# The start of an adjacency kernel: first tile in four transfers, small weights by another queue and multiplied first, identity matmuls ahead, x in three parts

## The chip, the cores and the metric

The kernel runs on one core of a Trainium2 chip. The metric is the device time of one execution in microseconds. Of several runs the median counts.

## What is computed

Two graph layers over 4096 nodes with 64 features each, and a dense 4096 x 4096 float32 matrix `adj` with few non-zero entries (64 MB; it must be read once). Before each layer the node features `x` are normalised and clipped at zero. Cut to what the program's start deals with:

```python
h = relu(layernorm(x))                       # (4096, 64)
# layer 0
hw = h @ W_gat
node_support = (A > 0) @ h                   # sums of h over the edges: "mask products"
edge_support = (softmax(scores(h, A, W_gat, a_gat)) * A) @ hw   # needs A @ h: "tile products"
x = x + d * gru(node_support, h) + d * gru(edge_support, h)     # d: diagonal of adj, A: adj without it
# layer 1
h = relu(layernorm(x))
out = x + w(adj) @ (h @ weight) + bias       # w: halving weights by a non-zero's rank in its row, last 100
```

## The kernel before, in words

`adj` comes as 32 slots of 128 x 4096 numbers, and each slot as two half-tiles of 128 x 2048 (1 MB). There are 64 half-tiles, and SBUF has a ring of four places for them (`tiles`, `RING = 4`). I number the half-tiles from 0. Half-tiles 0 to 3 are loaded ahead of a loop (`for u in range(RING)`, L188), the others in a loop over `it` (L206 to L212), where SyncE waits until TensorE (`tiles_used`) and ScalarE (`signs_kept`) have used the place. Half-tile 4 is the first that the loop issues.

For each half-tile
- VectorE clears the diagonal piece in one of the two halves of a slot (L553, `own_step`);
- ScalarE makes its signs as fp8 (`keep_signs`, L361), 2048 numbers a row;
- TensorE does four matmuls of the float32 half-tile with `h` (`tile_products`; the trace has eight records for them, since float32 goes in two), and then twelve of the fp8 signs with three bf16 parts of `h`, which GpSimd makes in `stage` (`mask_products`). They add up in PSUM over all slots, so TensorE takes half-tiles strictly in order: tile products of n, mask products of n, tile products of n+1. Two matmuls that write different halves of PSUM's rows run side by side.
- VectorE later turns the signs into rank codes (`lane_step`).

The features are normalised in pairs of slots, one pair in each turn of `it`: VectorE's statistics (`stats`, `aggregate`), GpSimd's factors (`factors`), ScalarE's `normed_x`. `x` comes in two transfers: slots 0 and 1 first, the other 30 later (L194). After the 64 half-tiles come scores, softmax, the GRU cells and the second layer; the change touches nothing of them.

Every transfer is issued by SyncE, in the order of the program. The queue holds x (64 KB), half-tile 0, three small weights (`WT`, `a2`, `win`, L192), half-tile 1, the rest of x, the diagonal, half-tiles 2 and 3, four bias vectors (L197), six gate weights (L203), three more (L205), and then the loop. The small weights are multiplied with each other on TensorE after half-tile 0's mask products (`small_w`), VectorE copies the products out (L569 and L570, `small_w_out`), and TensorE's tile products of half-tile 1 wait for the copies, because half-tile 1 starts PSUM bank 7 anew, where the products lie:

```python
if n == 1:
    pe.wait_ge(small_w_out, 4)
```

TensorE starts only when all 19 constants that GpSimd makes are there (`pe.wait_ge(consts, N_CONST)`). In the trace SyncE is SP, TensorE PE, VectorE DVE, ScalarE ACT and GpSimd POOL. `win`, `WT` and `a2` lie in rows of `signs` that aren't in use yet, so the trace calls them signs.

Of the kernel before, what the change touches and what calls it, by code (L numbers as in the profile page):

```python
# [55 lines left out]
WIE, WHE, GAT, WHN = (n * G for n in range(4))  # L56

def fast_layers(nc, outer, run_flag, run_ready, stored, adj, adj_diag, x, WT, a2, wie, wie_neg, whe, win, whn, bie, bhe, bin_, bhn, w1, b1, out):
    assert MAX_NEIGH + 1 < FLAG - 1
    with ExitStack() as ctx:  # L60
# [3 lines left out]
        def sem(name):  # L64
            return outer.enter_context(nc.semaphore(name))
# [84 lines left out]
        x_loaded = [sem(f"x_loaded{c}") for c in range(2)]  # L150
# [29 lines left out]
        def chunk(c):  # L180
            return slice(c * BANK, (c + 1) * BANK)
# [4 lines left out]
        def _(sp):  # L186
            sp.dma_start(xs[:, 0:2, :], x[:, 0:2, :]).then_inc(x_loaded[0], 16)
            for u in range(RING):  # L188
                sp.dma_start(tiles[:, u * TW:(u + 1) * TW], adj[:, u * TW:(u + 1) * TW]).then_inc(tile_loaded[u], 16)
                if u == 0:  # L190
                    for dst, src in ((wt_s, WT), (a2_s, a2), (win_s, win)):
                        sp.dma_start(dst, src).then_inc(w_loaded, 16)  # L192
                if u == 1:
                    sp.dma_start(xs[:, 2:S, :], x[:, 2:S, :]).then_inc(x_loaded[1], 16)  # L194
                    sp.dma_start(diag[:, :], adj_diag).then_inc(diag_loaded, 16)
            for rows, at, b in ((slice(0, F), 0, bie), (slice(0, F), 3, bhe), (slice(F, P), 0, bin_), (slice(F, P), 3, bhn)):
                sp.dma_start(cell_b[rows, at:at + 3], b.rearrange("(c p) -> p c", p=F),  # L197
                             allow_slow_non_contiguous=True).then_inc(bias_loaded, 16)
# [143 lines left out]
        def _(act):  # L342


            act.wait_ge(consts, N_CONST)
# [9 lines left out]
            def keep_signs(it):  # L355
                for u in range(RING):
                    k, half = divmod(u, 2)
                    act.wait_ge(tile_loaded[u], it * 16 + 16)
                    if half == it // (S // 4):
                        act.wait_ge(own_step, it * 2 + (k + 1))  # L360
                    act.activation(signs[:, it * (2 * N) + u * TW:it * (2 * N) + (u + 1) * TW].bitcast(FP8),  # L361
                                   tiles[:, u * TW:(u + 1) * TW], ACT.Sign,
                                   accum_out=sign_sum[:, it * RING + u:it * RING + u + 1], saturate=False)\
                        .then_inc(signs_kept, 1)
                    if u == 2 and it < S // 2 - 1:
                        normed_x(it + 1)
# [109 lines left out]
        def _(dve):  # L476
# [68 lines left out]
            def keep_marks(it):  # L545
                last = it == S // 2 - 1
                for u in range(RING):
                    k, half = divmod(u, 2)
                    slot = it * 2 + k
                    if half == own_of(slot):  # L550
                        dve.wait_ge(tile_loaded[u], it * 16 + 16)
                        own = slice(slot % 2 * N + slot * P, slot % 2 * N + (slot + 1) * P)
                        dve.tensor_tensor(tiles[:, own], tiles[:, own], offdiag[:, :], ALU.mult).then_inc(own_step, 1)  # L553
                    if u == 1 and not last:
                        if it == 0:
                            dve.wait_ge(x_loaded[1], 16)
                        dve.wait_ge(prep, it * 4 + 4)
                        stats(it + 1)
# [7 lines left out]
                    if it == 0 and u == 1:  # L566
                        dve.wait_ge(small_w, 1)
                        for f in (0, F):
                            dve.tensor_copy(cell_w[f:f + F, GAT:GAT + G], ps[0:F, 7, 0:G]).then_inc(small_w_out, 1)  # L569
                            dve.tensor_copy(score_w[f:f + F, f // 32:f // 32 + 2], ps[0:F, 7, G:G + 2]).then_inc(small_w_out, 1)  # L570
                        dve.wait_ge(diag_loaded, 16)
                        dve.tensor_scalar(nz_d, diag[:, :], 0.0, -1.0, ALU.not_equal, ALU.mult).then_inc(own_marked, 1)
                        dve.wait_ge(own_marked, 1)
                        dve.tensor_scalar(own_mark[:, :], nz_d, -float(FLAG - 1), None, ALU.mult).then_inc(own_marked, 1)
                        dve.wait_ge(own_marked, 2)
# [7 lines left out]
            dve.memset(room_pairs, LANE * 257).then_inc(room_clear, 1)  # L583
            dve.wait_ge(consts, N_CONST)
            dve.wait_ge(room_clear, 1)
# [178 lines left out]
        def _(pe):  # L764
# [3 lines left out]
            pe.wait_ge(consts, N_CONST)  # L768

            def tile_products(n):  # L770
# [4 lines left out]
                pe.wait_ge(tile_loaded[u], 16 * (n // RING) + 16)  # L775
# [6 lines left out]
                for q in (2 * half, 2 * half + 1):  # L782
                    for c in range(2):
                        at = u * TW + (2 * (q % 2) + c) * BANK
                        last = mm(ps[c * F:(c + 1) * F, Q + q, :], h[:, slot, :], tiles[:, at:at + BANK], slot == 0)
# [15 lines left out]

            for n in range(2 * S - 2):
                tile_products(n)
                mask_products(n)
                if n == 0:


                    pe.wait_ge(w_loaded, 16 * 3)
                    mm(ps[0:F, 7, 0:G], wt_s, win_s, True, True)
                    mm(ps[0:F, 7, G:G + 2], wt_s, a2_s, True, True).then_inc(small_w, 1)  # L810

# [1268 lines left out]
```

## Time and profile before

| | us |
|---|---|
| median of 3 runs | 367.58 |
| the three runs | 365.94, 367.58, 368.14 |
| profiled execution, its own time | 366.77 |
| its span, first to last instruction | 364.0 |
| PE busy | 333.7 |
| DVE busy | 270.6 |
| ACT busy | 257.2 |
| POOL busy | 195.7 |

The span runs from the first instruction to the last; times in the trace count from its start. Busy times of engines overlap. A matmul's end is modelled, so a busy PE isn't PE at its peak.

### The profile page before, as it was taken

The numbers are of one execution on the slowest core, as the hardware profiler recorded it, in microseconds if no ns is written. First come the engines' busy times: TensorE is split into PE (matmuls) and PEld (weight loads), VectorE is DVE, ScalarE is ACT, GpSimd is POOL, SyncE is SP. The second block draws the span as 40 slices with busy tenths as digits, with TensorE's granted clock in tenths as the row PEclk, the third lists the DMA queues.
The fourth block names the chain that finished last, engine by engine and source line by source line (L and its number), as shares of the span: only waits on it lengthen the run. The fifth ranks groups of instructions, "written<-read, shape, count | busy, mean of one in ns | idle before, by whom it ended". The sixth has DMA issues, their size and how long they took to land.

```text
span 364.0 us, 7517 instructions
## 1 busy us (share of the span) xinstructions
PE 333.7 (92%) x2732; PEld 178.7 (49%) x2734; DVE 270.6 (74%) x629; ACT 257.2 (71%) x256; POOL 195.7 (54%) x378
## 2 busy tenths in 40 slices
PE   1899999999999999999999995679999999998890
PEld 0445455555544445554445574345555545544460
DVE  3357877777777777777776867979999999997331
ACT  4557876867678676767676859728898898989400
POOL 6133644364436343544352000389997999999950
PEclk9999999999999999999999999889999999999996
DMA  7989999999999999999995050020020000000003
GB/s 273 345 327 411 397 369 349 348 349 349 349 349 347 350 348 350 346 348 346 349 350 213 0 119 0 0 59 2 3 59 2 2 2 1 3 2 0 2 13 111
DMA packets 13400, 72.28 MB, mean 199 GB/s; under 512 B 2928, under 2 KB 3504, under 8 KB 5168
## 3 DMA queue, kind: packets, MB, share of 16 engines
q1 hardware_dynamic: 13360, 71.76, 54.1%
q8 instruction: 24, 0.39, 0.4%
q14 instruction: 16, 0.13, 0.1%
HBM read 68.60 MB, written 1.05 MB: 191 GB/s over the span
## 4 chain that ended last, share of the span: by engine, by line
PE 63%; POOL 18%; SPq 4%; issue 4%; DVE 3%; ACT 3%; DMA 2%; POOLq 0%; ACTq 0%
PE ps L766 63%; POOL rs_nm L313 3%; POOL h_s L317 2%; POOL stage_b L330 2%; SPq L203 2%; POOL stage_b L328 2%; POOL stage_b L324 2%; POOL rs_nm L311 2%; POOL rest L326 2%; DMA tiles<-in_adj 2%; POOL h_s L314 1%; POOL h_s L319 1%; POOL rs_nm L316 1%; DVE signs L612 1%; ACT counts L411 1%
## 5 line engine op out<-in xcount | busy, mean ns | idle before, releaser
L361 ACT ACTIVATE signs<-tiles 128x2048 fp8e4<-128x2048 f32 x64 | 121.8, 1904 | 48.3 <-DVE tiles L553 44.8
L766 PE MATMUL ps<-signs,stage_b 128*64 128x512 fp8e4 (+1 forms) x1092 | 133.3, 382 | 0.5 <-POOL stage_b L330 0.3
L766 PE MATMUL ps<-tiles,h 128*64 128x512 f32 x512 | 123.9, 600 | 8.4 <-DVE tiles L553 7.4
L766 PEld LDWEIGHTS ps<-signs,stage_b 128*64 128x64 bf16 x1092 | 72.1, 111 | 73.9 <-issue 35.9
L766 PEld LDWEIGHTS ps<-tiles,h 128*64 128x64 f32 x512 | 43.0, 138 | 50.8 <-issue 43.5
L277 POOL TENSOR_TENSOR stage_b<-h,ones 128x64 bf16<-128x64 f32 x32 | 17.2, 538 | 80.5 <-PE ps L766 78.7
L502 DVE TENSOR_SCALAR signs<-signs 128x1024 uint16<-128x1024 uint16 x64 | 27.2, 425 | 40.5 <-PE ps L766 40.5
L517 DVE TENSOR_TENSOR signs<-room_t,signs 128x1024 uint16<-128x1024 uint16 x64 | 46.8, 731 | 0.0
L612 DVE TENSOR_TENSOR signs<-room_t,signs 128x1024 uint16<-128x1024 uint16 x64 | 46.0, 764 | 0.7 <-ACT room_t L397 0.7
L411 ACT ACTIVATE signs<-signs,flag_off 128x2048 int16<-128x2048 uint8 x20 | 39.5, 1994 | 6.8 <-PE ps L766 4.7
L766 PE MATMUL ps<-counts,stage_b 128*64 128x512 bf16 x228 | 27.9, 394 | 6.0 <-issue 6.0
L411 ACT ACTIVATE counts<-signs,flag_off 128x2048 int16<-128x2048 uint8 x14 | 27.6, 1993 | 7.5 <-PE ps L766 7.5
L521 DVE TENSOR_SCALAR room_t<-signs 128x1024 uint16<-128x1024 uint16 x64 | 30.1, 470 | 0.1
L506 DVE TENSOR_SCALAR signs<-signs 128x1024 uint16<-128x1024 uint16 x64 | 29.9, 467 | 0.1
L311 POOL TENSOR_TENSOR rs_nm<-mean_var,consts_t 128x2 f32<-128x2 f32 x16 | 8.8, 550 | 38.5 <-DVE mean_var L700 38.5
L411 ACT ACTIVATE h<-signs,flag_off 128x2048 int16<-128x2048 uint8 x13 | 25.7, 1992 | 2.1 <-PE ps L766 2.1
L766 PE MATMUL ps<-h,stage_b 128*64 128x512 bf16 x216 | 25.2, 380 | 1.1 <-POOL stage_b L330 1.1
L766 PE MATMUL ps<-tiles,cell_w 64*64 64x256 f32 x384 | 24.1, 396 | 1.6 <-ACT tiles L417 1.6
L766 PEld LDWEIGHTS ps<-counts,stage_b 128*64 128x64 bf16 x228 | 13.3, 114 | 18.5 <-issue 8.2
L352 ACT ACTIVATE h<-xs,rs_nm 128x64 f32<-128x64 f32 x32 | 12.3, 432 | 11.5 <-POOL rs_nm L265 11.5
L279 POOL TENSOR_TENSOR rest<-h,stage_b 128x64 f32<-128x64 f32 x32 | 18.7, 585 | 2.5
L313 POOL TENSOR_TENSOR rs_nm<-rs_nm,consts_t 128x2 f32<-128x2 f32 x16 | 19.3, 1206 | 1.3
(122 smaller groups left out, 378.8 us busy)
## 6 DMA issues: line engine op xcount, KB each, us to landing
tiles<-in_adj SPq DMA_DIRECT2D x64, 1024.0 KB, 4.9
tiles<-tiles SPq DMA_DIRECT2D x16, 128.0 KB, 2.4
out<-xs SPq DMA_DIRECT2D x4, 256.0 KB, 2.1
xs<-in_x SPq DMA_DIRECT2D x1, 960.0 KB, 8.4
cell_w<-in_wie SPq DMA_DIRECT2D x2, 48.0 KB, 7.3
cell_w<-in_whe SPq DMA_DIRECT2D x2, 48.0 KB, 5.9
cell_w<-in_whn SPq DMA_DIRECT2D x2, 48.0 KB, 5.5
xs<-in_x SPq DMA_DIRECT2D x1, 64.0 KB, 2.0
```

The lines of the kernel that those rows point to most:

```text
L277: pool.tensor_tensor(hi, hs, ones[:, 0:F], ALU.mult).then_inc(staged, 1)
L279: pool.tensor_tensor(rest[:, 0:F], hs, hi, ALU.subtract).then_inc(staged, 1)
L311: pool.tensor_tensor(rs, var, c_eps, ALU.add).then_inc(gru_p, 1)
L313: pool.tensor_tensor(rs, rs, c_half, ALU.pow).then_inc(gru_p, 1)
L361: act.activation(signs[:, it * (2 * N) + u * TW:it * (2 * N) + (u + 1) * TW].bitcast(FP8), tiles[:, u * TW:(u + 1) * TW], ACT.Sign, accum_ ...
L411: act.activation(places[n % DEPTH], codes[:, half_at(n) * TW:(half_at(n) + 1) * TW], ACT.Relu, bias=flag_off[:, :], scale=float(UNIT)).the ...
L502: dve.tensor_scalar(half_of(n), half_of(n), ONE_BITS * 257, None, ALU.bitwise_and).then_inc(stripped, 1)
L506: dve.tensor_scalar(half_of(n), half_of(n), TO_MARK, None, ALU.mult).then_inc(marked, 1)
L517: dve.tensor_tensor(half_of(n), room_of(half), half_of(n), ALU.add).then_inc(lane_coded, 1)
L521: dve.tensor_scalar(room_of(half), half_of(n), (FLAG - 1) * 257, None, ALU.bitwise_and)\
L612: dve.tensor_tensor(half, room_pairs[:, v * (TW // 2):(v + 1) * (TW // 2)], half, ALU.add).then_inc(coded, 1)
L766: return pe.matmul(dst, lhsT, rhs, start=start, stop=stop, skip_group_check=True)
```

## The change

The diff cut to its core (waits that follow the new semaphores in the same way are left out):

```diff
@@ block.sync
             sp.dma_start(xs[:, 0:2, :], x[:, 0:2, :]).then_inc(x_loaded[0], 16)
-            for u in range(RING):
+            for q in range(Q):
+                sp.dma_start(tiles[:, chunk(q)], adj[:, chunk(q)]).then_inc(piece_loaded[q], 16)
+            for u in range(1, RING):
                 sp.dma_start(tiles[:, u * TW:(u + 1) * TW], adj[:, u * TW:(u + 1) * TW]).then_inc(tile_loaded[u], 16)
-                if u == 0:
-                    for dst, src in ((wt_s, WT), (a2_s, a2), (win_s, win)):
-                        sp.dma_start(dst, src).then_inc(w_loaded, 16)
                 if u == 1:
-                    sp.dma_start(xs[:, 2:S, :], x[:, 2:S, :]).then_inc(x_loaded[1], 16)
+                    sp.dma_start(xs[:, 2:8, :], x[:, 2:8, :]).then_inc(x_loaded[1], 16)
                     sp.dma_start(diag[:, :], adj_diag).then_inc(diag_loaded, 16)
+            sp.dma_start(xs[:, 8:S, :], x[:, 8:S, :]).then_inc(x_loaded[2], 16)
@@ block.scalar
+            for dst, src in ((wt_s, WT), (a2_s, a2), (win_s, win)):
+                act.dma_start(dst, src).then_inc(w_loaded, 16)
             act.wait_ge(consts, N_CONST)
@@ keep_signs
-                    act.wait_ge(tile_loaded[u], it * 16 + 16)
+                    if it == 0 and u == 0:
+                        for q in range(Q):
+                            act.wait_ge(piece_loaded[q], 16)
+                    else:
+                        act.wait_ge(tile_loaded[u], it * 16 + (0 if u == 0 else 16))
@@ keep_marks
+                    if it == 0 and u == 0:
+                        dve.wait_ge(small_w, 1)
+                        for f in (0, F):
+                            dve.tensor_copy(cell_w[f:f + F, GAT:GAT + G], ps[0:F, 7, 0:G]).then_inc(small_w_out, 1)
+                            dve.tensor_copy(score_w[f:f + F, f // 32:f // 32 + 2], ps[0:F, 7, G:G + 2]).then_inc(small_w_out, 1)
+                        dve.memset(room_pairs, LANE * 257).then_inc(room_clear, 1)
+                        dve.wait_ge(room_clear, 1)
                     if u == 1 and not last:
                         if it == 0:
                             dve.wait_ge(x_loaded[1], 16)
+                        if it == 3:
+                            dve.wait_ge(x_loaded[2], 16)
@@ block.tensor
-            pe.wait_ge(consts, N_CONST)
@@ tile_products
+                        if n == 0:
+                            pe.wait_ge(piece_loaded[2 * q + c], 16)
@@ block.tensor
+            pe.wait_ge(consts, N_CONST - 3)
+            for n in range(WARM):
+                mm(ps[:, 6, 0:P], ident[:, :], ident[:, :], True, True)
+            pe.wait_ge(w_loaded, 16 * 3)
+            mm(ps[0:F, 7, 0:G], wt_s, win_s, True, True)
+            mm(ps[0:F, 7, G:G + 2], wt_s, a2_s, True, True).then_inc(small_w, 1)
```

`WARM` is 6, `Q` is 4, and `chunk(q)` is 512 columns. Half-tile 0 comes in four transfers of 128 x 512 with a semaphore each. The small weights are issued by ScalarE and multiplied ahead of half-tile 0. TensorE starts when `ident` is made and does six 128 x 128 matmuls on it. `x` comes as slots 0 and 1, slots 2 to 7, and slots 8 to 31 behind half-tile 3.

The two orders below are SP's queue from its first transfer, before the change and after it (the size of a transfer is that of its target; half-tiles are 128x2048).

```order
L187 DMA xs<-in_x 128x128
L189 DMA tiles<-in_adj 128x2048
L192 DMA signs<-in_WT 64x64
L192 DMA signs<-in_a 64x2
L192 DMA signs<-in_win 64x192
L189 DMA tiles<-in_adj 128x2048
L194 DMA xs<-in_x 128x1920
L195 DMA diag<-in_adj_diag 128x32
L189 DMA tiles<-in_adj 128x2048 x2
L197 DMA cell_b<-in_bie 64x3x1
```

After the change:

```order
L189 DMA xs<-in_x 128x128
L191 DMA tiles<-in_adj 128x512 x4
L193 DMA tiles<-in_adj 128x2048
L195 DMA xs<-in_x 128x384
L196 DMA diag<-in_adj_diag 128x32
L193 DMA tiles<-in_adj 128x2048 x2
L197 DMA xs<-in_x 128x1536
L199 DMA cell_b<-in_bie 64x3x1
```

The small weights are gone from this queue, and the large part of x has moved from ahead of half-tile 2 to behind half-tile 3. Biases, gate weights and the loop follow in both as they did.

PE's queue at its start, before the change, with the semaphores each row waits for:

```order
L766 MATMUL ps<-tiles,h 64x512 [waits tile_loaded0,own_step,h_ready,consts]
L766 MATMUL ps<-tiles,h 64x512 x3
L766 MATMUL ps<-signs,stage_b 64x512 [waits signs_kept,staged]
L766 MATMUL ps<-signs,stage_b 64x512 x11
L766 MATMUL ps<-signs 64x192 [waits w_loaded]
L766 MATMUL ps<-signs 64x2
L766 MATMUL ps<-tiles,h 64x512 [waits small_w_out,tile_loaded1]
```

PE's queue at its start after the change:

```order
L780 MATMUL ps<-ident 128x128 [waits consts]
L780 MATMUL ps<-ident 128x128 x5
L780 MATMUL ps<-signs 64x192 [waits w_loaded]
L780 MATMUL ps<-signs 64x2
L780 MATMUL ps<-tiles,h 64x512 [waits piece_loaded0,own_step,h_ready]
L780 MATMUL ps<-tiles,h 64x512 [waits piece_loaded1]
L780 MATMUL ps<-tiles,h 64x512 [waits piece_loaded2]
L780 MATMUL ps<-tiles,h 64x512 [waits piece_loaded3]
L780 MATMUL ps<-signs,stage_b 64x512 [waits signs_kept,staged]
L780 MATMUL ps<-signs,stage_b 64x512 x11
L780 MATMUL ps<-tiles,h 64x512 [waits small_w_out,tile_loaded1]
```

The products of the small weights stand ahead of half-tile 0 behind six new matmuls, and each of its four tile products waits for its own part.

DVE's queue at its start after the change; before it, the memset of room_t stood ahead of the first L564 row (then L553), and the four copies stood behind the second pair of BN_AGGR:

```order
L500 BN_AGGR mean_var<-moments 128x2 x2
L564 TENSOR_TENSOR tiles<-tiles,offdiag 128x128 [waits piece_loaded0,consts]
L568 COPY cell_w<-ps 64x192 [waits small_w]
L569 COPY score_w<-ps 64x2
L568 COPY cell_w<-ps 64x192
L569 COPY score_w<-ps 64x2
L570 MEMSET room_t 128x2048
L496 BN_STATS moments<-xs 128x6 [waits prep,x_loaded1,room_clear]
```

The copies moved ahead of the statistics of the second pair of slots, and the memset moved behind the copies.

## Rows read from the trace of the kernel before

**Rows 1.** The page, part 1: busy us of each engine, share of the span, instructions.
```profile
PE 333.7 (92%) x2732; PEld 178.7 (49%) x2734; DVE 270.6 (74%) x629; ACT 257.2 (71%) x256; POOL 195.7 (54%) x378
```

**Rows 2.** Timeline of PE, 7 to 28: start, length, instructions, idle time before and its releaser.
```profile
7.37 3.68 PE L766 MATMUL ps<-tiles,h 128*64 128x512 f32 x8 [7.37 <-DVE tiles L553]
10.81 2.63 PE L766 MATMUL ps<-signs,stage_b 128*64 128x512 fp8e4 x12
13.37 0.60 PE L766 MATMUL ps<-signs 64*64 64x192 f32 x4
15.02 1.94 PE L766 MATMUL ps<-tiles,h 128*64 128x512 f32 x8 [1.05 <-DVE score_w L570]
...
24.26 1.94 PE L766 MATMUL ps<-tiles,h 128*64 128x512 f32 x8
26.35 1.49 PE L766 MATMUL ps<-signs,stage_b 128*64 128x512 fp8e4 x12 [0.16 <-ACT signs L361]
```

**Rows 3.** The chain that ended last, whole span, pieces in order: start, length, what.
```profile
18.25 5.54 DMA tiles<-in_adj
...
26.35 181.05 PE ps L766 x1208
```

**Rows 4.** Timeline of SP's queue, the first 20 us (length is SP's own time).
```profile
1.71 0.57 SPq L192 DMA_DIRECT2D signs<-in_WT  x1
...
9.03 1.58 SPq L203 DMA_DIRECT2D cell_w<-in_wie  x1
...
11.29 1.47 SPq L203 DMA_DIRECT2D cell_w<-in_whn  x1
12.81 1.80 SPq L203 DMA_DIRECT2D cell_w<-in_wie  x1
...
18.25 20.84 SPq L211 DMA_DIRECT2D tiles<-in_adj  x9
```

**Rows 5.** Windows: length, busy us by engine, granted clock, DMA share, GB/s.
```profile
2.00:4.00 2.00, 0.00 (x0) 0.00 (x0) 0.77 (x6) 0.28 (x2) 1.60 (x7) 1.00 0.90 268
...
9.00:15.30 6.30, 5.25 (x24) 2.22 (x22) 1.80 (x10) 2.33 (x4) 1.28 (x4) 1.00 1.02 419
15.30:20.30 5.00, 5.00 (x34) 2.43 (x32) 3.22 (x9) 4.58 (x6) 1.03 (x3) 1.00 0.62 132
```

**Rows 6.** DMA totals from 0 to 10.61 and from 0 to 14.61.
```profile
DMA packets 815, 3.12 MB, mean 294 GB/s; under 512 B 251, under 2 KB 443, under 8 KB 558
...
DMA packets 1170, 4.83 MB, mean 330 GB/s; under 512 B 399, under 2 KB 591, under 8 KB 719
```

**Rows 7.** Timeline of ACT, POOL and DVE, single pieces of the first 20 us.
```profile
0.79 1.28 ACT L346 ACT_TABLE_LOAD   x1 [0.79 <-PEq L2070]
...
2.01 0.29 POOL L242 TENSOR_SCALAR_AFFINE_SELECT ident<-ident 128x128 f32<-128x128 f32 x1
...
3.82 1.76 DVE L583 MEMSET room_t<- 128x2048 uint16 x1 [0.38 <-issue]
...
5.11 0.77 ACT L352 ACTIVATE h<-xs,rs_nm 128x64 f32<-128x64 f32 x2 [1.51 <-POOL rs_nm L265]
...
12.62 0.35 DVE L488 BATCH_NORM_STATS2 moments<-xs 128x6 f32<-128x64 f32 x2 [5.40 <-DMA xs<-in_x]
...
18.32 1.91 ACT L361 ACTIVATE signs<-tiles 128x2048 fp8e4<-128x2048 f32 x1
```

**Rows 8.** DMA issues: queue, number, KB, median us from issue to landing.
```profile
signs<-in_win SPq DMA_DIRECT2D x1, 48.0 KB, 4.2
```

**Rows 9.** Timeline of PE, 227 to 247.
```profile
227.60 1.47 PE L766 MATMUL ps<-both,dd_t 128*128 128x64 f32 x8 [2.99 <-DVE dd_t L677]
228.99 4.08 PE L766 MATMUL ps<-tiles,cell_w 64*64 64x256 f32 x48
...
244.17 2.82 PE L766 MATMUL ps<-tiles,cell_w 64*64 64x256 f32 x48
```

**Rows 10.** Windows: the stretch after that gap.
```profile
228.00:232.00 4.00, 4.00 (x39) 2.70 (x42) 3.93 (x8) 1.95 (x2) 0.00 (x0) 0.57 0.00 0
```

More of the change, by code:

```diff
@@ L56 @@
 WIE, WHE, GAT, WHN = (n * G for n in range(4))
+WARM = 6
 def fast_layers(nc, outer, run_flag, run_ready, stored, adj, adj_diag, x, WT, a2, wie, wie_neg, whe, win, whn, bie, bhe, bin_, bhn, w1, b1, out):
@@ L149, in fast_layers @@
          stripped, restored, counted, own_marked) = map(sem, names)
-        x_loaded = [sem(f"x_loaded{c}") for c in range(2)]
+        x_loaded = [sem(f"x_loaded{c}") for c in range(3)]
+        piece_loaded = [sem(f"piece_loaded{c}") for c in range(Q)]
         states_loaded = [sem(f"states_loaded{n}") for n in range(2)]
@@ L550, in keep_marks @@
                     if half == own_of(slot):
-                        dve.wait_ge(tile_loaded[u], it * 16 + 16)
+                        if it == 0 and u == 0:
+                            dve.wait_ge(piece_loaded[0], 16)
+                        else:
+                            dve.wait_ge(tile_loaded[u], it * 16 + (0 if u == 0 else 16))
                         own = slice(slot % 2 * N + slot * P, slot % 2 * N + (slot + 1) * P)
                         dve.tensor_tensor(tiles[:, own], tiles[:, own], offdiag[:, :], ALU.mult).then_inc(own_step, 1)
+                    if it == 0 and u == 0:
+                        dve.wait_ge(small_w, 1)
[4 more added lines that the diff above has]
+                        dve.wait_ge(room_clear, 1)
                     if u == 1 and not last:
@@ L566, in keep_marks @@
                     if it == 0 and u == 1:
[L567 to L570, printed above, removed]
                         dve.wait_ge(diag_loaded, 16)
@@ L582, in _ @@
             aggregate()
-            dve.memset(room_pairs, LANE * 257).then_inc(room_clear, 1)
             dve.wait_ge(consts, N_CONST)
-            dve.wait_ge(room_clear, 1)
             for it in range(S // 2):
@@ L774, in tile_products @@
                     pe.wait_ge(h_ready, slot + 1)
-                pe.wait_ge(tile_loaded[u], 16 * (n // RING) + 16)
+                if n:
+                    pe.wait_ge(tile_loaded[u], 16 * (n // RING) + (0 if u == 0 else 16))
                 if half == slot // (S // 2):
@@ L804, in _ @@
                 mask_products(n)
[L805 to L810, printed above, removed]
             for n in (2 * S - 2, 2 * S - 1):
```

## The prediction

> **What bounds the kernel now.** First the page: PE is busy 333.7 of 364.0 us [rows 1], so a gain must come out of PE's stream. The timeline of PE [rows 2] shows how that stream starts. Nothing runs before 7.37. Half-tile 0 goes at half rate: its eight matmul records take 3.68 us, those of half-tile 1 take 1.94; its twelve mask records take 2.63, later ones 1.49. The profile gives a granted clock of 1.00 for these stretches [rows 5], yet equal work takes twice as long, so I read the lower of the two levels (1.2 GHz against 2.4 GHz) off the durations. The small weights' product follows at 13.37, and PE idles 1.05 us until 15.02 for the copies of it. After 26.35 the chain has 1208 matmul records in 181.05 us [rows 3]; at 20 to a half-tile that is 3.00 us each. The obvious reading is that what lies before 15.02 is start-up, of which up to 5 us can go.
>
> The chain of waits [rows 3] warns against it. It doesn't run through PE's first matmuls. It comes down SP's own queue to the issue at 18.25 of half-tile 4, the first of the loop at L206, from there through 5.54 us of transfer to 23.79, through ScalarE's signs (the releaser in [rows 2]) to PE at 26.35, and then stays on PE. PE waits only 0.16 us there, because two things arrive together: PE ends half-tile 3 at about 15.02 + 9.0 = 24.0, and half-tile 4 is there at 23.8. A PE that starts earlier meets this transfer and waits for it. So the question is what the change does to half-tile 4's arrival.
>
> **What holds half-tile 4.** SP issues 23 transfers before it. A small one normally takes SP 0.57 us, but three of the six of L203 take 1.58, 1.47 and 1.80 [rows 4]: together 3.1 us more. DMA is full then, at 419 GB/s from 9.00 to 15.30 [rows 5]. Counting packets says why SP is slow. A transfer of 128 rows is 128 packets and 16 for the semaphore; one of 64 rows makes 80; a bias vector of 64 x 3 single numbers makes 208. By the ends of the first and the last of the long issues SP has issued 2160 and 2400 packets by this count, and 815 and 1170 have moved [rows 6]: 1345 and 1230 are open. My reading is that SP is held once some 1230 to 1350 packets are open. Afterwards DMA runs dry, 132 GB/s from 15.30 to 20.30 [rows 5], and that hole lies just ahead of half-tile 4.
>
> **The change part by part.**
> *The tile in four parts.* SP issues four transfers of 2 KB rows for one of 8 KB rows. Three more issues at 0.57 or less are at most 1.8 us with their gaps. Their data: no load with 2 KB rows is in the trace. One bound is the 419 GB/s of whole tiles, the other the 268 GB/s of 2.00 to 4.00, which hold the 512 B rows of x and the start [rows 5]; below nothing it can't go, since DMA is full. For 1.05 MB that is 2.5 or 3.9 us, a loss of 0 to 1.4. I take 0.3: 2 KB lies nearer to the large rows, as the 512 B stretch holds the start as well.
> The Trainium skill, DMA: Bandwidth & Descriptors, section Bandwidth, says to batch transfers to at least 1 MiB, and its fit of 2.0 us fixed plus the bytes, an estimate by that page, would make four parts one after another 6 us dearer than one whole. In the trace an issue doesn't wait for the transfer ahead of it, so I give that sum no weight.
>
> *Small weights on ScalarE's queue.* Their three issues, each like the 0.57 at 1.71, leave SP, 1.8 us with gaps: this pays for the parts. For x there is one more issue, against some tenths for which the tile's issues are shorter than 0.57, so the biases are issued when they are now. On ScalarE they stand ahead of the table load of 1.28 us; 0.8 + 1.8 + 1.3 makes 3.9, and the first normalisation waits for POOL until 5.11 [rows 7]. They cost nothing; without that cover it would be 1.8 us. Issued by 2.1, the last is there at 6.3 if it takes its 4.2 us of now [rows 8], which was behind a whole tile; sooner otherwise.
>
> *Products first, six matmuls on the identity.* These start when POOL has made ident, 2.3 [rows 7]. They are 128 columns wide where a record of 512 takes about 0.46 at half rate for half of the array (3.68 over eight), so some 2.6 us and done near 4.9, beside nothing that matters. The products end at 5.5 to 6.9, and half-tile 0 starts at 5.6 (h is ready about then [rows 7]) to 6.9, not 7.37. DVE's memset of 1.76 us moves behind the copies, into the wait of 5.40 us for x [rows 7]. The stretch from 13.37 to 15.02 goes: 1.65 us. Half-tile 0 takes 3.44 + 2.56 at half rate (7.37 to 10.81 to 13.37); so its masks end at 12.0 to 12.9, or near 10.8 if the clock is up earlier. With 3.0 for each of half-tiles 1 to 3 PE is through them at 19.8 to 21.9, not 24.0.
>
> *x in three parts.* 0.79 MB go behind half-tile 3. At 419 GB/s half-tiles 2 and 3 land 1.9 us sooner, and ScalarE took half-tile 3 at 18.32 without a wait [rows 7], so it is there by 16.4; the middle part of x lands near 10.5, where DVE now gets it at 12.62. None of these holds PE. But the last part of x now stands ahead of biases and weights.
>
> *Half-tile 4.* The bytes ahead of it are the same. Of packets SP's queue gets 432 more for the parts and 144 more for x, and 240 fewer for the small weights. The 432 are gone by 8 us. At 14.61, with 4.83 MB moved, SP has now issued four of the six weights. After the change, with the same bytes moved, about 100 packets of the last x and 832 of biases are open; 1230 leave room for 298 of weights, which is 3.7 of them. So SP is held as long as now, and issues half-tile 4 at 18.2 to 18.7; it lands at 23.8 to 24.3.
>
> **The sum.** Arrival of half-tile 4: no gain (bounds: 3.1 us earlier if nothing held SP, 1.9 later if parts are slow and SP is held longer). Against it stands PE's clock. PE will idle from about 20.5 to 24.2, 3 to 4 us. Where it idled 2.99 us in this trace, the next 48 matmul records of 64x256 took 4.08 us where later 48 take 2.82 [rows 9], which is 1.26 more, and the granted clock from 228 to 232 was 0.57 [rows 10]. I add 1.26, less 0.16 that half-tile 4's masks wait anyway: +1.1. PE is the bound for 181 us after it, so this reaches the end. The profiled execution took 366.77 us (span 364.0 and 2.77 around it), 0.81 under the median of 367.58. The sum is 367.9 on its time and 368.7 on the median; I put the time midway, 368.3.
> The Trainium skill, TensorE: Matmul & The Clock Gate, Part 1, has the low clock as the default that activity lifts, and under HAM oscillation a wait for DMA that lowers it again. The trace agrees with the second in the gap of 2.99 us. By the first the identity matmuls would be worth up to 3 us, the half rate of half-tile 0; I find that spent in the wait.
>
> **Rivals.** (a) **Forecast**, 0.38: the lead is swallowed at half-tile 4 and the clock falls. +1.1, with bounds 0.5 and 1.9 where part or more of the stretch is at the low level.
> (b) **Swallowed, clock stays up**, 0.20: the idle time of 1.05 us didn't slow the matmuls after it [rows 2], and other waits may split the gap. -0.2 to +0.5, about 367.3.
> (c) **Supply comes earlier**, 0.30: SP may be freed by the landing of whole large transfers; the first and second long issues end at 10.61 and 12.76, close to when tile 1 and x land now, and these land earlier after the change. SP gains 1 to 2 us, half-tile 4 with it, and the gap in PE gets too short for the clock. -1 to -2.5, about 365.5; with no hold at all -3.3.
> (d) **Half-tile 4 later**, 0.12, the slow side: 2 KB rows at the lower rate put all behind them up to 1.4 us back, and the packets of the last x hold SP by one issue more. It decides from 0.5 us of delay on; with the fallen clock +2 to +3.5, about 370.
> The change might also not do what it says: ScalarE's issues could slip behind the table load. In the order of instructions they stand ahead, and even behind it only the products move, by 1.3, ahead of the same wait. That has no chance of its own.
>
> **How the numbers follow.** One per cent (3.7 us) is about what a measurement of this kernel can tell from no change. Faster needs the far tail of (c) or a surprise in the start: 0.06. Slower needs the far tail of (d): 0.06. Same: 0.88. The range holds (a), (b) and nearly all of (c) and (d): 364.8 to 370.3.
>
> **What would show it.** Right: PE busy from 2.3, its first tile product near 6, no wait for copies; the loop's first tile issue still near 18.3, with three or more long issues of weights; PE's longest early wait, 3 to 4 us, just before half-tile 4; tile products behind it at 3 us or more in place of 1.94; then PE unbroken for 181 us. Wrong: the loop's first issue moves by over 1 us, or PE stays at full rate behind the gap, or half-tiles 1 to 3 wait for data so that no lead forms.

## The result and the profile after

The changed kernel takes 369.74 us (median of 8 runs, 369.15 to 370.83), the kernel before 367.31 (8 runs): ratio 1.0063, 95% interval 1.0044 to 1.0082. It is slower by about 2.4 us, clearly more than its runs scatter and less than one per cent. The forecast was 368.3 with a range of 364.8 to 370.3. The profiled execution took 369.70 us, its span is 368.0; before it was 366.77 and 364.0.

The span grew by more than the time. What lies around the span, the time less the span, is 1.70 to 2.33 us in the eight runs of the changed kernel; in the profiled execution before it was 2.77, and in the 86 runs of the kernel before that stand beside the experiments it is 2.86 to 4.14, in the median 3.4 to 3.7. So about 1.7 us of the loss inside the span are hidden in the time. e7 and e11 below show that this comes with the identity matmuls. What happens in that time no trace here shows, since a trace begins and ends with the span.

The timeline of PE in the changed kernel answers to [rows 2]:

```profile
2.36 2.93 PE L780 MATMUL ps<-ident 128*128 128x128 f32 x12 [2.36 <-POOL ident L244]
6.19 1.01 PE L780 MATMUL ps<-signs 64*64 64x192 f32 x4 [0.91 <-DMA signs<-in_win]
7.13 3.59 PE L780 MATMUL ps<-tiles,h 128*64 128x512 f32 x8
10.78 1.49 PE L780 MATMUL ps<-signs,stage_b 128*64 128x512 fp8e4 x12
...
20.09 1.49 PE L780 MATMUL ps<-signs,stage_b 128*64 128x512 fp8e4 x12
25.83 3.68 PE L780 MATMUL ps<-tiles,h 128*64 128x512 f32 x8 [4.25 <-DVE tiles L564]
29.27 2.33 PE L780 MATMUL ps<-signs,stage_b 128*64 128x512 fp8e4 x12
31.41 1.90 PE L780 MATMUL ps<-tiles,h 128*64 128x512 f32 x8
```

The lead is there: half-tile 0's masks go at full rate at 10.78, and PE is through half-tile 3 at 21.6 in place of 24.3. Then PE waits 4.25 us, its longest early wait, and half-tile 4's tile products take 3.68 us in place of 1.94, its masks 2.33 in place of 1.49. Half-tile 4 is done at 31.41, where half-tile 5 begins; before it was 26.35 + 1.29 = 27.64.

The chain of waits, whose two pieces answer to [rows 3]:

```profile
19.27 6.09 DMA tiles<-in_adj
25.83 185.33 PE ps L780 x1216
```

Half-tile 4 lands at 25.36, not at 23.79. From 25.83 on PE carries the chain without a break, so nothing is given back. SP's queue answers to [rows 4]:

```profile
5.82 1.35 SPq L193
...
11.36 1.89 SPq L205
13.29 1.71 SPq L205
19.27 6.09 DMA tiles<-in_adj
```

These are SP's pieces in the same chain. Two weight issues are long where there were three, but half-tile 3's issue has become long too (1.35), and the loop's first issue comes at 19.27, 1.02 later.

The prediction's count of open packets can be redone here. At the ends of the two long weight issues SP has issued 2576 and 2656 packets by its rule, and 1303 and 1407 of its queue have moved: 1273 and 1249 are open, within the forecast's 1230 to 1350. At the end of half-tile 3's long issue it is only 1440 - 733 = 707. So that one has another cause, which stays open; the same issue took 0.54 to 0.63 us in e3, e4 and e10, whose queues are the same up to there.

The windows of the changed kernel, to be read against [rows 5] and [rows 10]:

```profile
4.00:9.00 5.00, 4.09 (x17) 2.54 (x17) 1.53 (x6) 1.30 (x4) 3.46 (x11) 1.00 0.94 296
9.00:15.30 6.30, 6.24 (x40) 2.62 (x38) 2.95 (x10) 4.00 (x5) 1.28 (x4) 1.00 1.02 399
15.30:20.30 5.00, 4.91 (x30) 2.01 (x28) 2.30 (x6) 4.19 (x6) 0.00 (x0) 1.00 0.94 242
20.30:24.00 3.70, 1.28 (x12) 0.56 (x8) 0.00 (x0) 0.00 (x0) 2.54 (x9) 1.00 0.85 238
24.00:36.00 12.00, 10.17 (x48) 4.21 (x50) 7.97 (x23) 8.65 (x10) 2.46 (x6) 0.72 1.00 401
```

The kernel before moved this in its stretch 4 to 9:

```profile
4.00:9.00 5.00, 1.63 (x4) 0.59 (x6) 2.03 (x2) 2.45 (x3) 3.37 (x11) 1.00 1.01 380
```

While the four parts pass, DMA gives 296 GB/s where it gave 380. This is the lowest of nine profiles with the parts; the others give 313 to 336 in this stretch, and four more profiles with the whole tile (e1, e6, e9, e11) 368 to 405. From 24 to 36 the granted clock is 0.72: both losses stand in these rows, the supply's and the clock's.

### The profile page after: what moved, and what is told of

Its sections match the earlier page's. It is cut to its first block, busy times and chain, and to the rows that moved or that the text cites. A ratio compares the mean times of both kernels' runs of the same rounds, so it can differ in the third digit from the quotient of the medians.

```text
span 368.0 us, 7546 instructions
## 1 busy us (share of the span) xinstructions
PE 338.7 (92%) x2744; PEld 174.8 (48%) x2746; DVE 270.8 (74%) x629; ACT 257.3 (70%) x256; POOL 194.5 (53%) x378
## 4 chain that ended last, share of the span: by engine, by line
PE 63%; POOL 18%; SPq 5%; issue 4%; DVE 3%; ACT 3%; DMA 2%; POOLq 0%; ACTq 0%
PE ps L780 63%; POOL rs_nm L315 3%; POOL h_s L319 2%; POOL stage_b L332 2%; POOL stage_b L330 2%; POOL stage_b L326 2%; DMA tiles<-in_adj 2%; POOL rs_nm L313 2%; SPq L205 2%; POOL rest L328 2%; POOL h_s L316 1%; POOL h_s L321 1%; POOL rs_nm L318 1%; DVE signs L626 1%; ACT counts L419 1%
## 5 line engine op out<-in xcount | busy, mean ns | idle before, releaser
L780 PEld LDWEIGHTS ps<-signs,stage_b 128*64 128x64 bf16 x1092 | 67.7, 110 | 79.1 <-issue 38.8
L780 PEld LDWEIGHTS ps<-tiles,h 128*64 128x64 f32 x512 | 40.6, 139 | 50.2 <-issue 41.2
L419 ACT ACTIVATE h<-signs,flag_off 128x2048 int16<-128x2048 uint8 x13 | 25.7, 1991 | 2.1 <-PE ps L780 2.1
L315 POOL TENSOR_TENSOR rs_nm<-rs_nm,consts_t 128x2 f32<-128x2 f32 x16 | 19.3, 1206 | 1.3
## 6 DMA issues: line engine op xcount, KB each, us to landing
xs<-in_x SPq DMA_DIRECT2D x1, 768.0 KB, 12.6
```

What stands on the lines that cost most here:

```text
L315: pool.tensor_tensor(rs, rs, c_half, ALU.pow).then_inc(gru_p, 1)
L419: act.activation(places[n % DEPTH], codes[:, half_at(n) * TW:(half_at(n) + 1) * TW], ACT.Relu, bias=flag_off[:, :], scale=float(UNIT)).the ...
L780: return pe.matmul(dst, lhsT, rhs, start=start, stop=stop, skip_group_check=True)
```

## The experiments

Each ran in five rounds beside the kernel before on the same chip, 6 to 12 executions each. The medians of the kernel before were 368.84, 367.81 and 368.43 in the three groups of four (e1 to e4, e5 to e8, e9 to e12), so ratios are compared and not times. The median span is given as its difference from that of the kernel before in the same group, and the granted clock as the median over all runs of the mean in a run; the kernel before has 0.975 to 0.977 there. Landings of half-tile 4 and the end of its masks are from one profile each.

| kernel | ratio to the kernel before | median span, us | granted clock | half-tile 4 lands | its masks end |
|---|---|---|---|---|---|
| before | 1 | 0 | 0.975 to 0.977 | 23.79 | 27.64 |
| changed | 1.0063 (1.0044 to 1.0082) | +4.0 (to the profile before) | 0.970 | 25.36 | 31.41 |
| e8 changed, again | 1.0071 (1.0048 to 1.0093) | +3.9 | 0.969 | 25.72 | 30.69 |
| e1 whole tile | 0.9976 (0.9948 to 1.0004) | +1.0 | 0.975 | 23.5 | 27.34 |
| e2 x in two | 0.9983 (0.9956 to 1.001) | +0.7 | 0.976 | 25.13 | 28.97 |
| e3 biases late | 0.998 (0.9954 to 1.0006) | +0.8 | 0.972 | 24.17 | 29.18 |
| e4 gap filled | 1.0069 (1.0039 to 1.0098) | +3.8 | 0.976 | 27.32 | 31.17 |
| e10 gap filled, again | 1.0035 (1.001 to 1.006) | +3.1 | 0.978 | 25.7 | 29.53 |
| e5 all late | 0.9907 (0.9874 to 0.9939) | -2.4 | 0.977 | 21.43 | 25.28 |
| e12 all late, again | 0.9884 (0.9842 to 0.9925) | -2.6 | 0.975 | 21.0 | 25.44 |
| e6 before, all late | 0.9963 (0.9939 to 0.9987) | -0.8 | 0.976 | 19.3 | 25.66 |
| e7 late, no identity | 0.9959 (0.9936 to 0.9981) | -1.4 | 0.975 | 21.0 | 24.81 |
| e9 late, whole tile | 0.997 (0.9944 to 0.9996) | +0.4 | 0.976 | 20.0 | 26.98 |
| e11 identity alone | 0.9957 (0.9923 to 0.9992) | +1.4 | 0.970 | 19.6 | 27.34 |

Two things stand in the columns in the middle. Around the span there are 1.7 to 1.9 us (medians) in every kernel with identity matmuls, and 3.4 to 3.7 in the three without (before, e6, e7). And the granted clock over all runs is 0.969 to 0.972 in the kernels whose profile shows low-rate products behind a wait (changed, e8, e3, e11) and 0.975 to 0.978 in all others: the clock's fall is not a matter of single profiles.

**e1: half-tile 0 in one transfer again.**

```diff
-            for q in range(Q):
-                sp.dma_start(tiles[:, chunk(q)], adj[:, chunk(q)]).then_inc(piece_loaded[q], 16)
+            sp.dma_start(tiles[:, 0:TW], adj[:, 0:TW]).then_inc(piece_loaded[0], 16)
```

(The waits of ScalarE and TensorE for the parts become waits for the one transfer.)

> The changed kernel with half-tile 0 loaded in one transfer again; all else of the change stays. My theory: the four parts of 2 KB rows moved slowly (0.81 MB from 5.0 to 8.0... in the changed kernel some 300 GB/s where the kernel before has 380) and cost everything behind them about 1.2 us, so the loop's first issue goes from 19.27 back to about 18.2 and half-tile 4 lands near 24.2 in place of 25.36. PE still waits over 2.9 us before it and its clock still falls. Time: about 1.1 us under the changed kernel, near 368.6, still above the kernel before. Rival (the split is free, the later part of x alone holds SP): half-tile 4 stays at 25.4 and the time at 369.7.

The ratio is 0.009 lower than the changed kernel's, 3.2 us: more than expected, and for a second reason that was not foreseen. PE's timeline:

```profile
2.36 2.93 PE L778 MATMUL ps<-ident 128*128 128x128 f32 x12 [2.36 <-POOL ident L243]
8.73 1.01 PE L778 MATMUL ps<-signs 64*64 64x192 f32 x4 [3.44 <-DMA signs<-in_win]
9.67 3.68 PE L778 MATMUL ps<-tiles,h 128*64 128x512 f32 x8
...
23.97 1.91 PE L778 MATMUL ps<-tiles,h 128*64 128x512 f32 x8
26.04 1.49 PE L778 MATMUL ps<-signs,stage_b 128*64 128x512 fp8e4 x12 [0.16 <-ACT signs L367]
```

The loop's first issue is back at 18.09 and half-tile 4 lands at 23.5, so in these profiles the parts did cost supply 1.2 us of issue and 1.9 of landing, as the theory has it. But the small weights now land only at 8.7: beside a transfer of 8 KB rows they come through later than beside 2 KB rows. PE starts half-tile 0 at 9.67, the lead is gone, and with it the gap and the low clock after it. The lead itself was what made the clock fall. The expectation of 1.1 us missed this.

**e2: x in two transfers again.**

```diff
-                    sp.dma_start(xs[:, 2:8, :], x[:, 2:8, :]).then_inc(x_loaded[1], 16)
+                    sp.dma_start(xs[:, 2:S, :], x[:, 2:S, :]).then_inc(x_loaded[1], 16)
...
-            sp.dma_start(xs[:, 8:S, :], x[:, 8:S, :]).then_inc(x_loaded[2], 16)
```

(VectorE's wait for the third part goes with it.)

> The changed kernel with x in two transfers as before (the large one between half-tile 1 and the diagonal). Theory: the last part of x costs SP one issue (0.5 us) and keeps 144 packets open; without it the loop's first issue comes 0.3 to 0.6 us earlier, but half-tiles 2 and 3 land 1.9 us later, which takes from PE's lead (it is through half-tile 3 at 21.4 now) without changing the end, as long as half-tile 4 comes last. The gap in PE gets shorter by 1 to 2 us, to 2 to 3 us, so the clock may stay up. Time: 0.4 under the changed kernel if the clock still falls (369.3), 2.4 under it if it doesn't (367.3). Rival (the order of x has nothing to do with it): 369.7 and a gap of 4.2 us.

```profile
16.85 1.94 PE L777 MATMUL ps<-tiles,h 128*64 128x512 f32 x8 [1.53 <-DVE tiles L563]
...
25.59 1.94 PE L777 MATMUL ps<-tiles,h 128*64 128x512 f32 x8 [2.14 <-DVE tiles L563]
27.68 1.49 PE L777 MATMUL ps<-signs,stage_b 128*64 128x512 fp8e4 x12 [0.16 <-ACT signs L368]
28.97 1.91 PE L777 MATMUL ps<-tiles,h 128*64 128x512 f32 x8
```

This comes nearest to changing the clock alone. Half-tile 4 lands at 25.13, 0.2 to 0.6 us ahead of the two profiles of the changed kernel. The idle time is the same kind of wait, but it comes in two pieces, 1.53 us before half-tile 2 and 2.14 before half-tile 4, and the products behind either take 1.94. From landing to the end of the masks it is 3.84 us, as before the change (3.85), where the changed kernel needs 6.05 in one profile and 4.97 in the other (e8). So the fallen clock costs 1.1 to 2.2 us. The ratio is 0.008 to 0.009 lower, 2.9 to 3.2 us, as expected for a clock that stays up; that is 0.5 us or more beyond what the two profiles show at half-tile 4, and the rest stays open. So the late part of x, which hurried half-tiles 2 and 3 that nobody was waiting for last, did harm by collecting PE's idle time in one piece.

**e3: biases behind the loop.** GpSimd's sum of them moves behind its last stage.

```diff
-            for rows, at, b in ((slice(0, F), 0, bie), ...
-                sp.dma_start(cell_b[rows, at:at + 3], b.rearrange("(c p) -> p c", p=F),
...
             with sp.Fori(1, S // 2) as it:
...
+            for rows, at, b in ((slice(0, F), 0, bie), ...
+                sp.dma_start(cell_b[rows, at:at + 3], b.rearrange("(c p) -> p c", p=F),
```

> The changed kernel with the four bias vectors (3 KB in 832 packets of 4 bytes and their semaphores) issued after the loop over half-tiles, and GpSimd's sum of them moved behind its last stage. Theory of open packets: SP isn't held any more (832 fewer of 1250 open), issues half-tile 4 at about 13.5 to 14.5, as soon as nine weights are issued; it lands behind the last part of x near 20 to 21, PE hardly waits, its clock stays up. Time: 4 to 5 us under the changed kernel, near 365, and 2 to 3 under the kernel before. Rival (SP is freed by the landing of whole large transfers, whatever the number of packets): the long issues of weights stay, the loop's first issue moves only by the four issues saved, 2.7 us, to 16.6, half-tile 4 lands at 22.5 or so, PE waits about 1.5 us; time near 366.3.

SP's queue has no long weight issue left, though of the bytes ahead of it only 3 KB have gone. Its last rows before the loop, and the windows of this kernel:

```profile
9.26 0.60 SPq L202 DMA_DIRECT2D cell_w<-in_whe  x1
9.89 0.70 SPq L202 DMA_DIRECT2D cell_w<-in_whn  x1
...
13.07 15.49 SPq L210 DMA_DIRECT2D tiles<-in_adj  x5
```

```profile
14.00:16.00 2.00, 2.00 (x16) 0.89 (x14) 1.57 (x5) 1.25 (x1) 0.00 (x0) 1.00 1.02 429
16.00:18.00 2.00, 1.87 (x15) 0.75 (x13) 1.46 (x4) 2.00 (x5) 0.69 (x2) 1.00 1.05 298
18.00:20.00 2.00, 2.00 (x14) 0.88 (x12) 0.00 (x0) 1.31 (x2) 0.61 (x2) 1.00 1.13 221
20.00:22.00 2.00, 1.39 (x14) 0.61 (x10) 0.00 (x0) 0.00 (x0) 0.45 (x2) 1.00 0.96 306
```

Half of the theory holds: removing 832 tiny packets ends SP's hold, and the loop's first issue comes at 13.07, against 16.6 by the rival. By the prediction's count 1067 packets are open then, below the 1230 at which SP was held. The same count gives 1298 and 1253 at the ends of the long issues of e1, 1259 in e4, and 1334 in e2, where a bias issue is the long one: the hold goes with the open packets, whatever transfer is next. The other half of the theory fell. Half-tile 4 took 11.10 us to land, at 24.17, PE waited 3.24 us and its clock fell; the time is 3.1 us under the changed kernel's instead of 4 to 5. From 18 to 22 the DMA engines are busy all the while (share 0.96 to 1.13) and move 221 to 306 GB/s, while 0.36 MB of weights in rows of 768 and 256 bytes stand in their queue; e5 shows that it is these. SP's hold had hidden a second hold in the same place.

**e4 and e10: the gap filled.** 76 matmuls that add zeros, between half-tiles 3 and 4 on PE. They leave the sums in PSUM as they are. GpSimd clears the zeros as one more constant, so PE starts at 2.50 instead of 2.36.

```diff
             for n in range(2 * S - 2):
+                if n == 4:
+                    for k in range(76):
+                        mm(ps[:, 3, 0:P], zeros, zeros)
                 tile_products(n)
```

> The changed kernel with 76 matmuls of 128x128 zeros, which add nothing to PSUM, between half-tile 3's mask products and half-tile 4's tile products: 76 x 0.056 = 4.3 us at full rate, so they end as half-tile 4 lands. Nothing of supply changes. Theory: 2.2 us of the loss are PE's lower clock after the gap (tile products 3.68 in place of 1.91, masks 2.33 in place of 1.49, less what masks wait for signs anyway). With the gap filled they go at full rate and the time falls by 1.5 to 2.2 us, to about 367.9; half-tile 4's landing at 25.4 keeps the rest. Rival (all of the loss is supply): the time stays at 369.7 or rises, by the matmuls that reach over the landing.

> e4_gap_filled once more. There half-tile 4 landed at 27.3, in the two profiles of the changed kernel at 25.4 and 25.7. If the zero matmuls delay nothing, this profile lands between 25.3 and 26.5, PE takes half-tile 4 at the full rate and the end of its masks is near 30; if they delay transfers, it lands at 27 or later again and the ratio stays at 1.007.

```profile
21.16 4.42 PE L781 MATMUL ps<-signs 128*128 128x128 bf16 x76
26.14 1.94 PE L781 MATMUL ps<-tiles,h 128*64 128x512 f32 x8 [0.57 <-DVE tiles L565]
28.24 1.49 PE L781 MATMUL ps<-signs,stage_b 128*64 128x512 fp8e4 x12 [0.16 <-ACT signs L370]
```

```profile
201.45 0.29 DVE L565 TENSOR_TENSOR tiles<-tiles,offdiag 128x128 f32<-128x128 f32 x1 [1.33 <-DMA tiles<-in_adj]
201.83 1.91 ACT L370 ACTIVATE signs<-tiles 128x2048 fp8e4<-128x2048 f32 x1 [0.81 <-DVE tiles L565]
```

This is e10. With the gap filled the products behind it take 1.94 and half-tile 4 ends 3.8 us after its landing, in both runs. e10's landing at 25.7 shows that the zeros need not delay it; the 27.32 of e4 may be scatter. The expectation of 1.5 to 2.2 us was missed in e4, whose ratio is that of the changed kernel; e10 is 1.0 to 1.3 us better, with intervals that overlap. Part of the difference goes at the end: both profiles show a wait of 0.8 to 1.2 us for ScalarE's signs near 204 that the changed kernel hasn't. The last two lines above lead back to the transfer: VectorE waited 1.33 us for that half-tile to land (0.92 in e4), and ScalarE for VectorE. So PE, which comes earlier, meets a transfer that doesn't.

**e8: the changed kernel again.**

> The changed kernel again, beside the others on one chip. Expected 1.006 of the kernel before, the loop's first issue at 19.3, half-tile 4 landing between 24.5 and 27 (it was 25.4, and 27.3 with the gap filled), which shows how much of the difference between single profiles is scatter of this landing. If it lands at 25.4 again, the 27.3 of the filled gap was no accident and matmuls on zeros delay transfers.

```profile
6.68 1.94 PE L780 MATMUL ps<-tiles,h 128*64 128x512 f32 x8
9.62 1.49 PE L780 MATMUL ps<-signs,stage_b 128*64 128x512 fp8e4 x12 [1.00 <-ACT signs L369]
...
26.19 3.39 PE L780 MATMUL ps<-tiles,h 128*64 128x512 f32 x8 [4.86 <-DVE tiles L564]
```

Here the clock was up in time for half-tile 0: its tile products take 1.94. That made PE wait 4.86 us instead of 4.25. What happens in half-tile 0 is worth nothing in this kernel. Half-tile 4's tile products take 3.39, but its masks are back at 1.48: 30.69 - 25.72 = 4.97 us from landing to the end, 1.1 more than before the change and half of what the first profile shows.

**e5 and e12: biases and all gate and output weights behind the loop.** The nine issues of L205 and L207 follow the biases of e3, and the loop stands ahead of both.

> The changed kernel with the biases and all nine gate and output weights issued after the loop over half-tiles, where they are needed 15 us later at the earliest; GpSimd's sum of biases behind its last stage. e3_biases_late took SP's hold away and half-tile 4 still landed at 24.17, because 0.37 MB of 768-byte and 256-byte rows stood ahead of it and the DMA engines gave 221 GB/s from 18 to 20 at a full busy share. Theory now: it is these small rows in the queue, more than SP's hold, that keep half-tile 4. Without them it is issued when half-tile 0 is used (10.8), follows the last part of x and lands near 20; PE, through half-tile 3 at 21.4, doesn't wait and its clock stays up, so half-tile 4 ends at 24.4 in place of 31.41 (27.64 in the kernel before). Time: 6 to 7 us under the changed kernel, 3 under the kernel before, ratio to it about 0.991. Rival (HBM and DMA can't deliver earlier whatever the order; the bytes ahead decide): landing at 23 or later, a gap of 2 us, ratio 0.998 or above.

> e5_all_late again beside the three others: ratio 0.991, half-tile 1 at 12.1 to 12.6, no wait of PE over 0.3 us between half-tile 0's masks and the end of the 64 half-tiles.

The chain of e5, and two of its windows:

```profile
11.07 10.36 DMA tiles<-in_adj
23.98 181.05 PE ps L780 x1208
```

```profile
18.00:20.00 2.00, 2.00 (x16) 0.92 (x14) 0.00 (x0) 1.61 (x2) 0.91 (x3) 1.00 1.05 441
20.00:22.00 2.00, 1.88 (x18) 0.77 (x14) 0.55 (x3) 0.16 (x1) 0.15 (x1) 1.00 0.98 410
```

The hole is gone: 441 and 410 GB/s where e3 had 221 and 306. Half-tile 4 lands at 21.4, later than the 20 expected but just as PE comes to it, and well ahead of the rival's 23; the unbroken stretch of PE starts at 23.98 instead of 25.83. Ratios 0.9907 and 0.9884: 3.4 and 4.3 us under the kernel before, 6 to 7 under the changed one. This version beats both. e12 had no wait of PE, as expected, but its half-tile 1 began at 13.40 instead of 12.1 to 12.6: the small weights landed at 6.81, and half-tile 0's masks took 2.31.

Moving GpSimd's sum isn't what helps here. In the changed kernel GpSimd waited for the biases until 20.77, and even so half-tile 4's bf16 parts were ready near 22.4, ahead of the 23.98 at which e5 takes them.

**e6: the kernel before with the same removal.**

> The kernel before with the same removal of biases and weights to behind the loop. Half-tile 4 lands near 19, but PE ends half-tile 3 only at 24.0, so the supply gains nothing there except the 0.4 us that half-tile 4 and its masks wait now: ratio 0.999. Rival (the small rows also slow PE's stream elsewhere, or the start isn't PE's): 0.995 or below. With e5_all_late this gives the worth of the change's lead where supply isn't in its way: 2.7 us (0.992 of this kernel).

0.9963, more than the 0.4 us expected. In its profile half-tile 0's masks take 1.55 us in place of 2.63, so the clock rose earlier in that execution. The loop issues half-tile 4 at 10.88 and it lands at 19.3, 4.4 us before PE needs it. Against it e5 and e12 are better by 2.1 to 2.9 us (0.9907 or 0.9884 against 0.9963). But some 1.7 us of this lie around the span. Inside it the change's lead, with supply out of the way, is worth 1.6 to 1.8 us by the median spans.

**e7: e5 without the identity matmuls** (`WARM = 0`).

> e5_all_late without the six identity matmuls (WARM = 0). They raised the clock at about 10.7 instead of 13.3 after the first PE work at 2.36. Without them PE starts at 6.1 with the small products and half-tile 0's masks and perhaps half of half-tile 1's tile products go at the lower rate: 1.3 to 2 us later than e5_all_late, all of it kept because supply isn't in the way; ratio to the kernel before 0.995 to 0.997. Rival (the identity matmuls are worth nothing, the clock comes up by the small products and half-tile 0 alone): equal to e5_all_late.

The ratio is 0.9959 against 0.9907 and 0.9884, as expected in size: `WARM` is the only edit, so the identity matmuls earn 1.9 to 2.8 us. But they earn it in another place than expected. Around the span e7 has 3.65 us, e5 and e12 1.74 and 1.73: 1.9 us of the difference. Inside the span 1.0 to 1.2 us are left by the medians. The profile of e7 shows half-tile 0's masks at 2.10 us in place of 1.74, yet half-tile 4's masks end at 24.81, before e5's 25.28; the rest of its span (364.8 to 361.8) lies behind the 64 half-tiles, and it is the longest of e7's twelve runs, whose median span is 362.9.

**e9: e5 with half-tile 0 whole.**

> e5_all_late with half-tile 0 in one transfer. It asks what the four parts are worth once nothing small stands ahead of half-tile 4. With the whole tile (e1_whole_tile) the small weights landed only at 8.7 and PE began half-tile 0 at 9.67 in place of 7.1, but the clock was up from its masks on and half-tile 1 came at 14.93 against 12.1. Theory: the parts let the small weights through and are worth that lead now: this kernel is about 2.4 us slower than e5_all_late, ratio to the kernel before 0.997. Rival (the parts' slow data cost more than they give): faster than e5_all_late.

```profile
9.11 1.01 PE L778 MATMUL ps<-signs 64*64 64x192 f32 x4 [3.82 <-DMA signs<-in_win]
10.05 3.68 PE L778 MATMUL ps<-tiles,h 128*64 128x512 f32 x8
```

0.997, as expected: with supply out of the way the four parts are worth some 2.3 to 3.2 us, since they let the small weights through at 6.2 to 6.9 instead of 9.1. Both sides have the identity matmuls, so next to none of this lies around the span (1.85 and 1.73 us). The parts that cost supply in the changed kernel pay here.

**e11: identity matmuls alone** on e6, ten of them; TensorE starts at `ident`, as in the changed kernel.

> e6_before_all_late (the kernel before, biases and weights behind the loop) with ten identity matmuls ahead of half-tile 0 and nothing else of the change. They run from 2.36 to about 7.0, so the clock is up for half-tile 0: its tile products take 1.9 in place of 3.7, its masks wait for ScalarE's signs at 9.1, and half-tile 1 starts near 12.2 in place of 13.6. Theory: 1.4 us under e6_before_all_late, ratio to the kernel before 0.992 to 0.993, which would be as good as e5_all_late with fewer parts. Rival (the clock doesn't come up sooner): equal to e6_before_all_late, 0.996.

```profile
2.36 4.64 PE L766 MATMUL ps<-ident 128*128 128x128 f32 x20 [2.36 <-POOL ident L242]
7.11 1.94 PE L766 MATMUL ps<-tiles,h 128*64 128x512 f32 x8
...
10.62 0.60 PE L766 MATMUL ps<-signs 64*64 64x192 f32 x4
13.58 3.51 PE L766 MATMUL ps<-tiles,h 128*64 128x512 f32 x8 [2.36 <-DVE score_w L570]
```

Missed: 0.9957, equal to e6, but not for the rival's reason. Half-tile 0 did go at full rate. The copies of the small products stand on VectorE behind the statistics, which wait for the large part of x until 12.0, so PE idled 2.36 us for them, the clock fell, and half-tile 1 took 3.51. Against the kernel before the median span is 2.2 us longer than e6's, and the 1.6 us saved around the span hide most of it. Starting early without moving the small products ahead only makes the wait behind it longer. It is the changed kernel's failure in small: a lead that ends in one wait.

## Why the prediction came out as it did

- **Where the gain goes** was right: the lead forms (PE through half-tile 3 at 21.6, in the forecast 19.8 to 21.9) and is swallowed by half-tile 4's transfer. e5, e12 and e9 show that the lead is real once that transfer is out of its way. Two smaller readings were off: half-tile 0 starts at 7.13 in the first profile (6.68 in e8), where 5.6 to 6.9 was forecast, and 5.6 + 6.0 is 11.6, not 12.0.
- **The arrival of half-tile 4** was mis-sized. The sum took no gain and no loss, 23.8 to 24.3; it was 25.36 and 25.72, 1.6 to 1.9 us later than before. Of this 0.9 to 1.0 is the loop's first issue (19.27 and 19.11, forecast 18.2 to 18.7). It is the same move of "over 1 us" that the prediction named as a sign of being wrong, passed by 0.02 in one profile and missed in the other; the long weight issues were two and not three. One term behind it is "their data", 0.3 us for rows of 2 KB. From 4 to 9 the windows say 296 GB/s against 380, which is 5.00 x (380 - 296) = 0.42 MB, or 1.1 us at 380; with the 313 to 336 of the other profiles it is 0.6 to 0.9. The bound of 1.4 held, the value chosen was too low. e1 takes 1.9 us of the landing back.
- **SP's hold by open packets** was right as to its cause (e3, and the counts of 1249 to 1334 in four kernels) and incomplete as to its weight. Rival (c), that landings of whole transfers free SP, fell with e3. But the prediction read 132 GB/s from 15.30 to 20.30 as a queue run dry. At a DMA share of 0.62 that is in part so. The rest is a queue full of small rows: with the hold gone and the share at 1.13, DMA gave 221 GB/s in e3. There the loop's first issue came 6.2 us earlier than in the changed kernel and the landing only 1.2, so the bound "3.1 us earlier if nothing held SP" isn't borne out.
- **The clock** fell as forecast. It cost 2.2 us in the first profile (6.05 us from landing to the end of the masks against 3.85) and 1.1 in the second (4.97), where the sum took 1.26 less 0.16, which is 1.1. So the price chosen is one of the two measured, at the low end. It also left out a part of its own row: behind the gap of 2.99 us the first eight records took 1.47 where later ones take 1.10. Both profiles of the changed kernel have the drop, e2, e4 and e10 do without it. Its worth in the time is less sure than in the profiles: e2 is 2.9 to 3.2 us better, e10 1.0 to 1.3 and e4 nothing.
- **The time around the span** had no term in the sum, which added 1.1 to the time before. The median span grew by 3.9 us and 1.7 of it were hidden there. This is luck: at the 3.4 us of the kernel before, the time would be about 371.4, outside the range.
- So the forecast's case (a) holds in mechanism, but its +1.1 doesn't: the loss is the +2 to +3.5 of rival (d). Of that rival's two reasons, slow parts and one more issue ahead, the first is worth 0.6 to 1.1 us and the second 0.5 us of SP's time (e2 issues at 18.72). At half-tile 4 the profiles lost 3.8 and 3.1 us, the medians of the time 2.1 and 2.4; the time around the span makes the difference.
- **Small weights on ScalarE's queue** hid as said (table load ends at 3.9, the first normalisation is at 5.26). Nothing in the prediction saw that their landing depends on the transfer beside them: 6.1 to 6.9 beside the four parts, 8.7 and 9.1 beside the whole tile.

The rule of the Trainium skill against small transfers (DMA: Bandwidth & Descriptors, section Bandwidth) was closer for the changed kernel than I allowed, in direction if not in the sum of 6 us: the four parts cost 0.6 to 1.1 us of rate. The fit behind that sum is given for single transfers issued by GpSimd; these are issued by SyncE and overlap. e9 shows the other side, that the parts gain 2.3 to 3.2 us once supply is out of the way. Of the small loads the four bias vectors cost 3.1 us in the changed kernel (e3), and the nine transfers of weights another 2.7 to 3.5 (e5, e12).

## What to carry to other kernels

Before you hurry an engine's start, follow the first transfer that it meets in steady flow; if that lands when it did, the lead turns into one long wait, and on TensorE the wait had a second price here, 1.1 to 2.2 us in the clock after it. Look at what stands in the queue ahead of that transfer, and ask of each piece when it is needed first: here thirteen small loads needed after 200 us stood ahead of a tile needed at 24. A window with a full DMA share and a low rate (1.13 and 221 GB/s in e3) was not an empty queue but one full of small rows. And compare the spans as well as the times: here the identity matmuls took 1.7 us off the time around the span, where no trace looks.

## What was not expected of the hardware

- One piece of PE's idle time of 4.25 or 4.86 us, and also of 3.24 and 2.36, was followed by the low clock; 1.53 and 2.14 us, 6.6 us apart, weren't.
- Around the span lie 1.7 to 1.9 us when PE has identity matmuls at its start (2.4 us into the span) and 3.4 to 3.7 when it hasn't, in the medians of all kernels. The cause is open.
- SP's issues grew to 1.5 to 2.8 us, from 0.6, with 1230 to 1350 of its packets open by the prediction's count, in five kernels. One long issue at 707 doesn't fit.
- Transfers from two queues seem to share the DMA engines unevenly by row size: 48 KB in 768-byte rows on ScalarE's queue took 4.1 to 4.8 us to land beside 2 KB rows on SP's, 6.7 (e1) and 7.05 (e9, 2.02 to 9.07) beside 8 KB rows.
- The tail behind the half-tiles differs from profile to profile by up to 3 us, in part with the clock. No experiment changes its work, though e3, e5 to e7, e9, e11 and e12 load biases or weights just ahead of it. The same 24 records took 4.50 in e5 and 5.33 in e9:

```profile
236.72 4.50 PE L780 MATMUL ps<-counts,stage_b 128*64 128x512 bf16 x24 [5.95 <-issue]
```

```profile
239.86 5.33 PE L778 MATMUL ps<-counts,stage_b 128*64 128x512 bf16 x24 [6.03 <-issue]
```

What sets where the clock falls in the tail stays open, and with it the 1.0 us inside the span between e5 and e7.
